# Edges from the clamped source are counted; eleven tiles of expert work move behind the edge loop

## The diff under test

A source index of N - 1 (6249) or above means the same row for every such edge. The change gives these edges, and those whose destination is dropped, an extra bit in the sort key (`SAME`), so that the sort puts them behind the others. A histogram by destination of the columns 576 to 800 of the sorted array is formed in `aggregate2`: one-hot matrices of the high and low part of the destination, multiplied on TensorE, 28 chunks of eight columns, one a step. `route` adds the count times the one row's weight and values to the sums. The edge loop shrinks from 99 to 76 steps, still two expert units a step, so it now holds 38 tiles; the 44 units of the other 11 tiles run in `route` on TensorE, ScalarE and VectorE, interleaved by a table of estimated costs with the gating and the reading back. Of the outputs 28 tiles go through DRAM (two a load now, three buffers), 13 stay in `y_keep`, and 8 are weighed straight from the matmul's result. The packing of the sort words moves from the end of `transform` into the first two steps of `aggregate2`. The core of the diff:

```diff
-STEPS = 2 * NT + 1
+STEPS = 76
 FI = STEPS // SETS
-TAIL = STEPS - FI * SETS
 FM = STEPS * ST
-
-KEEP = NT - NT // 4 * 3
-NOUT = NT - KEEP
+H0, H1 = 576, 800
+NHE = (H1 - H0) // HC
+assert FI * SETS == STEPS and NHE * HC == H1 - H0
+
+EP = 2
+FA = STEPS * EP // NE
+NOUT, KEEP = 28, 13
+NDIR = NT - NOUT - KEEP
 BITS = 13
+SAME = 1 << BITS
...
-        def words(step):
-
-            v = nc.vector
-            step(v.tensor_scalar(esrc_i, esrc_i, float(N - 1), None, ALU.min))
-            step(v.tensor_scalar(edst_i, edst_i, float((1 << BITS) - 1), None, ALU.min))
-            step(v.tensor_scalar(edst_i, edst_i, BITS, WORD, ALU.logical_shift_left, ALU.bitwise_or))
-            step(v.tensor_tensor(g["key"][0].bitcast(I32), edst_i, esrc_i, ALU.bitwise_or))
...
-            words(Chain(dve, t_words))
...
+        WORDS = 4
+        UNPACK = -(-(WORDS + sorter.before(sorter.CHANGES - 1) + 1) // PER)
+        COUNT = UNPACK + 3
+        assert COUNT + NHE < G2 - 1
...
+                step(v.scalar_tensor_tensor(same, dst, float(N), same, ALU.is_ge, ALU.max))
+                step(v.tensor_scalar(dst, dst, float(SAME - 1), None, ALU.min))
+                yield
+                step(v.scalar_tensor_tensor(dst, same, float(SAME), dst, ALU.mult, ALU.add))
+                step(v.tensor_scalar(dst, dst, BITS, WORD, ALU.logical_shift_left, ALU.bitwise_or))
...
+                counted, high = spare_i[:, H0:H1], ed["rel"].bitcast(I32)[:, 0:H1 - H0]
+                step(v.tensor_scalar(high, counted, 7, None, ALU.arith_shift_right))
+                step(v.tensor_scalar(g["dst_hi"][:, 0:H1 - H0], high, float(SAME // P), None, ALU.subtract))
+                step(v.tensor_scalar(counted, counted, P - 1, None, ALU.bitwise_and))
+                step(v.tensor_copy(g["dst_lo"][:, 0:H1 - H0], counted))
+                step(v.tensor_copy(iota_t[:, :, :], iota[:, :].unsqueeze(2).to_broadcast([P, P, HC])))
+                dve.sem_inc(hused, 2)
...
+            def count_onehots(n):
+                s = n % 2
+                dve.wait_ge(hused, n + 1)
+                for o, key, size in ((oh_lo[s], g["dst_lo"], P), (oh_hi[s], g["dst_hi"], NT)):
+                    last = v.tensor_tensor(o[:, :, :], iota_t[:, 0:size, :],
+                                           key[:, n * HC:(n + 1) * HC].unsqueeze(1).to_broadcast([P, size, HC]), ALU.is_equal)
+                last.then_inc(hoh, 1)
+
+            steps = itertools.chain(words(Chain(dve, s_words)), sorter.vector_steps(dve))
...
+                if 0 <= k - COUNT < NHE:
+                    count_onehots(k - COUNT)
...
+                n = k - COUNT
+                if 0 <= n < NHE:
+                    pe.wait_ge(hoh, n + 1)
+                    for t in range(HC):
+                        last = t_.matmul(ps_cnt[:, 0:NT], oh_lo[n % 2][:, :, t], oh_hi[n % 2][:, :, t],
+                                         start=(n == 0 and t == 0), stop=(n == NHE - 1 and t == HC - 1),
+                                         skip_group_check=True)
+                    last.then_inc(hused, 1)
...
-                with act.Fori(0, FI) as i:
+                with act.Fori(0, FI - 1) as i:
                     body(i)
-                body(FI, last=True)
+                body(FI - 1, last=True)
...
+    TG = 2
+    F = 3
     Q = NOUT // TG
     NX = (NE + 1) * D
+    U = (NT - FA) * NE
+    UK = (NOUT + KEEP - FA) * NE
...
+        def output():
+
+            n = done[0]
+            tile, e = FA + n // NE, n % NE
+            done[0] += 1
+            dve.wait_ge(r_ymm, n + 1)
+            if n < UK:
+                v.tensor_tensor(y_keep[:, tile - NOUT, e * D:(e + 1) * D], ps_y[n % 2][:, 0:D], b2[:, e, :],
+                                ALU.add).then_inc(r_y, 1)
+                return
+            if n > UK:
+                dve.wait_ge(r_dir, n - UK)
+            v.tensor_tensor(part[n % 2][:, :], ps_y[n % 2][:, 0:D], b2[:, e, :], ALU.add).then_inc(r_y, 1)
+            dve.wait_ge(r_y, n + 1)
+            x = x_late(tile - NOUT)
+            v.scalar_tensor_tensor(x, part[n % 2][:, :], gate[:, tile, e:e + 1], x, ALU.mult, ALU.add).then_inc(r_dir, 1)
+
+        def ask():
+            dve.sem_inc(r_act, 1)
+            asked[len(asked) + 1] = done[0]
...
+            step(v.tensor_tensor(same[:, :, :], same[:, :, :], node["cnt"][:, :].unsqueeze(2).to_broadcast([P, NT, HEADS]),
+                                 ALU.mult))
+            step(v.tensor_tensor(den[:, :, :], den[:, :, :], same[:, :, :], ALU.add))
+            yield 0.7
+            step(v.tensor_tensor(gt[:, :, :, :], same_row[:, HEADS:VAL].rearrange("p (h e) -> p h e", h=HEADS)
+                                 .unsqueeze(1).to_broadcast([P, NT, HEADS, NE]), bc(same[:, :, :]), ALU.mult))
+            yield 1.0
...
+        def combine():
+            for q in range(Q):
+                dve.wait_ge(r_in[q % F], (q // F + 1) * 16)
+                for e in range(NE):
+                    for a in range(TG):
+                        if e > 0:
+                            dve.wait_ge(r_add, q * (NE * TG) + (e - 1) * TG + a + 1)
+                        x = yx[q % F][:, a, NE * D:NX]
+                        v.scalar_tensor_tensor(x, yx[q % F][:, a, e * D:(e + 1) * D], gate[:, q * TG + a, e:e + 1], x,
+                                               ALU.mult, ALU.add).then_inc(r_add, 1)
+                        yield 0.55
+
+        spent = -8.0
+        for cost in gates():
+            spent += cost
+            if spent >= 3.4 and done[0] < UK:
+                output()
+                spent = 0.0
+        dve.wait_ge(r_xk, 48)
+        for cost in combine():
+            spent += cost
+            if spent >= 2.9 and done[0] < U:
+                output()
+                spent = 0.0
+        while done[0] < U:
+            output()
...
+            if q >= 1 and q - 1 + F < Q:
+                sp.wait_ge(r_out[(q - 1) % F], ((q - 1) // F + 1) * 16)
+                load(q - 1 + F)
+        for i in range(NDIR):
+            sp.wait_ge(r_dir, (i + 1) * NE)
+            t = NOUT + KEEP + i
+            rows = min(N - t * P, P)
+            sp.dma_start(out[t * P:t * P + rows, :], x_late(KEEP + i)[0:rows, :]).then_inc(r_dout, 16)
...
+        def gelu(n):
+            e = n % NE
+            act.wait_ge(r_h, n + 1)
+            if n >= 2:
+                act.wait_ge(r_ymm, n - 1)
+            for f in range(FC):
+                last = A.activation(hid[n % 2][:, f, :], ps_h[n % 2][:, f * P:(f + 1) * P], ACT.Gelu,
+                                    bias=b1[:, e * FC + f:e * FC + f + 1])
+            last.then_inc(r_hh, 1)
...
+        kept = None
+        for n in range(U):
+            gelu(n)
+            for i, before in asked.items():
+                if before + 1 == n:
+                    answer(i)
+                    if i == 4:
+                        kept = 0
+            if kept is not None and kept < KEEP:
+                weigh_kept(kept)
+                kept += 1
...
+        def up(n):
+            tile, e = FA + n // NE, n % NE
+            if n >= 2:
+                pe.wait_ge(r_hh, n - 1)
+            for f in range(FC):
+                for h in range(DC):
+                    last = mm(ps_h[n % 2][:, f * P:(f + 1) * P], w1[:, h, e, f * P:(f + 1) * P],
+                              xt[:, h, tile * P:(tile + 1) * P], start=(h == 0), stop=(h == DC - 1), skip_group_check=True)
+            last.then_inc(r_h, 1)
+
...
+        for i in range(4):
+            turn(i)
+        for n in range(U + 2):
+            if n < U:
+                up(n)
+            if n == 1:
+                for i in range(4, NB):
+                    turn(i)
+            if n >= 2:
+                down(n - 2)
```

More of the change, by code:

```diff
@@ L1097, in aggregate2 @@
         left_rel = sb("left_rel", [P, GT])
+        iota_t = sb("iota_t", [P, P, HC], BF16)
+        oh_lo = [sb(f"ohlo{s}", [P, P, HC], BF16) for s in range(2)]
+        oh_hi = [sb(f"ohhi{s}", [P, NT, HC], BF16) for s in range(2)]
         far_max = sb("far_max_e", [P, 2])
@@ L1714, in gat_edges @@
         y_keep = sb("y_keep", [P, KEEP, NE * D])
+        hid = [sb(f"ehid{s}", [P, FC, P]) for s in range(2)]
+        ps_h = [pb(f"ps_eh{s}") for s in range(2)]
+        ps_y = [pb(f"ps_ey{s}") for s in range(2)]
+        w1, w2, b1, b2 = (expert[n] for n in ("w1", "w2", "b1", "b2"))
         with ExitStack() as m:
-            w1, w2, b1, b2 = (expert[n] for n in ("w1", "w2", "b1", "b2"))
-            EP = 2
             W = PIECES * 2 * HEADS
@@ L1840, in body @@
                 def body(i, last=False):
-                    for s in range(TAIL if last else SETS):
+                    for s in range(SETS):
                         j = i * SETS + s
-                        if not last or s + 3 < TAIL:
+                        if not last or s + 3 < SETS:
                             act.wait_ge(S["row"], j + 1)
@@ L1847, in body @@
                             windows(j + 3, (s + 3) % SETS)
```

(106 more changed lines are left out.)

310 lines of the change are left out of this document (165 added, 145 removed).

## The program it belongs to

```python
x = x + gcn(gcn(layernorm(x)))            # 100,000 edges, 256 values each
x2 = layernorm(x)
h = (x2 @ W_gat).reshape(M, 4, 4)
src, dst = edge_index plus one self-loop per node     # drawn from 0..8191
e = leaky_relu(a_src[src] + a_dst[dst], 0.2)          # a gather clamps to node 6249
ee = exp(e - segment_max(e, dst)[dst])
denom = segment_sum(ee, dst)                          # dst >= 6250 is dropped
agg = segment_sum(h[src] * (ee / denom[dst]), dst) + b_gat
scores = layernorm(agg, ln_gamma, ln_beta).mean(heads)
g = softmax over the two highest of four scores
out = x + sum over e of g[e] * (gelu(x2 @ W1[e] + b1[e]) @ W2[e] + b2[e])
```

## Where the time went without the edit

| | value |
|---|---|
| median of three runs | 2730.28 us |
| the profiled execution, its own time | 2722.41 us |
| span of its trace | 2720.8 us |
| mean granted TensorE clock | 0.918 of full speed |
| busy: TensorE (matmul) | 2145.4 us, 79% |
| busy: GpSimd | 1823.2 us, 67% |
| busy: VectorE | 1532.3 us, 56% |
| busy: ScalarE | 1266.7 us, 47% |
| first and last gather of the edge loop start at | 1593.5 and 2583.4 us |

### Its profile

The page is one execution under the profiler, slowest core; times in us unless marked ns, Lnnn a source line. Parts: engine busy times, 40 slices in busy tenths (PEclk is TensorE's granted clock), DMA queues, the critical chain, the costliest instruction groups (busy, mean ns, idle before and its releaser), DMA issues. The chain is left out here.

```text
span 2720.8 us, 54901 instructions
## 1 busy us (share of the span) xinstructions
PE 2145.4 (79%) x16992; PEld 1985.0 (73%) x16992; DVE 1532.3 (56%) x4563; ACT 1266.7 (47%) x2934; POOL 1823.2 (67%) x1849
## 2 busy tenths in 40 slices
PE   6578798898897999996566938888888888888810
PEld 5567788888786999995556838777777777777710
DVE  8867665555445666667112645555555555545486
ACT  6333344344436333333332526666666666666621
POOL 6177777666652777777774047777777777777737
PEclk9998899999998999997877969999999999999955
DMA  3233435445445666655333352222222222111157
GB/s 106 95 98 100 149 110 185 147 141 175 149 147 171 188 193 184 192 184 156 105 105 98 126 26 37 36 35 37 36 35 35 36 36 37 21 9 10 9 202 266
DMA packets 194397, 285.89 MB, mean 105 GB/s; under 512 B 76934, under 2 KB 148036, under 8 KB 193092
## 3 DMA queue, kind: packets, MB, share of 16 engines
q0 software_dynamic: 74928, 150.04, 21.2%
q1 hardware_dynamic: 79720, 121.58, 14.3%
q10 hardware_dynamic: 39596, 12.35, 1.9%
HBM read 209.57 MB, written 74.25 MB: 104 GB/s over the span
## 5 line engine op out<-in xcount | busy, mean ns | idle before, releaser
L1788 POOL DMA_INDIRECT nrow<-node_tab,eidx x792 | 749.8, 947 | 264.0 <-issue 241.1
L773 PE MATMUL ps_agg<-oh,msg 128*128 128x128 f32 x3840 | 556.2, 307 | 170.4 <-DMA msg<-table,src_i 162.6
L773 PEld LDWEIGHTS ps_agg<-oh,msg 128*128 128x128 f32 x3840 | 530.8, 220 | 203.3 <-issue 158.4
L881 POOL DMA_INDIRECT msg<-table,src_i x488 | 479.5, 983 | 192.0 <-issue 143.5
L1184 POOL DMA_INDIRECT msg<-table,src_i x472 | 460.4, 975 | 205.1 <-issue 138.9
L2071 PE MATMUL ps_ey<-big,ehid 128*128 128x256 f32 x1568 | 382.2, 387 | 133.5 <-DVE y_keep L1947 133.5
L2071 PEld LDWEIGHTS ps_ey<-big,ehid 128*128 128x128 f32 x1568 | 284.9, 192 | 181.0 <-issue 116.8
L2063 PE MATMUL ps_eh<-agg,big 128*128 (+1 forms) x3136 | 393.6, 279 | 2.0 <-ACT ehid L1836 2.0
L2063 PEld LDWEIGHTS ps_eh<-agg,big 128*128 128x128 f32 x3136 | 374.7, 192 | 16.4 <-ACT ehid L1836 2.4
L848 ACT ACTIVATE oh<-iota,nrel 128x128 f32<-128x128 f32 x488 | 156.0, 391 | 402.0 <-PE ps_agg L773 395.0
L1156 ACT ACTIVATE oh<-iota,nrel 128x128 f32<-128x128 f32 x472 | 150.6, 390 | 365.8 <-PE ps_agg L773 359.5
(11 more groups left out here) (266 smaller groups left out, 3081.4 us busy)
## 6 DMA issues: line engine op xcount, KB each, us to landing
a_tab<-big SPq DMA_DIRECT2D x9, 3136.0 KB
big<-a_tab SPq DMA_DIRECT2D x63, 448.0 KB, 3.6
yx_dram<-y_keep SPq DMA_DIRECT2D x144, 128.0 KB
msg<-table,src_i POOLq DMA_INDIRECT x960, 2.9
nrow<-node_tab,eidx POOLq DMA_INDIRECT x792
table<-x_sb SPq DMA_DIRECT2D x14, 896.0 KB, 4.1
agg<-yx_dram SPq DMA_DIRECT2D x6, 1920.0 KB, 8.6
yx_dram<-x_sb SPq DMA_DIRECT2D x7, 896.0 KB, 4.1
```

The lines of the kernel that those rows point to most:

```text
L773: last = t_.matmul(ps[:, h * WIN:(h + 1) * WIN], msg[:, t, h * P:(h + 1) * P], oh[:, t, :], start=(t == 0), stop=(t == GT - 1), skip_group ...
L881: nc.gpsimd.indirect_dma_start(msg[s][:, t, :], None, g["table1"], bass.IndirectOffsetOnAxis(ap=g["src_i"][:, at:at + 1], axis=0)).then_in ...
L1788: nc.gpsimd.indirect_dma_start(nrow[s][:, t, :], None, node_tab, bass.IndirectOffsetOnAxis(ap=idx[s][:, t:t + 1], axis=0)).then_inc(done, 16)
```

## Measured

The edit saved 5.7% of the run time.

The changed kernel takes 2574.68 us (median of four runs, 2569.20 to 2581.75) against 2731.03 us before (four runs): a ratio of 0.9431, with a 95% interval of 0.9406 to 0.9455. That is 156 us less. The profiled execution took 2573.39 us, its trace spans 2571.4 us.

A forecast was written before the change was run, and what follows sets the result against it. The prediction took GpSimd's gathers to pace the edge loop and TensorE to become the bound in routing. Its terms summed as 2730 - 230 + 64 - 1 = 2563 us, between 2543 and 2590.

The forecast's parts named there:

- the loop gives back 230 us: Edge loop: 23 of 99 steps go, each staying at GpSimd's 10.0 us, so 230 us less.
- routing costs 64 us more: Routing stage behind the loop: 190 us expected where it takes about 126 us, +64 us.
- all the rest one us less: Outside loop and routing: the sum takes off 1 us; edge-word packing leaving the first transform, 2 or 3 us at most.
- a unit was priced at 3.93 us: Routing: one expert unit costs TensorE (259.4 + 251.2) / 130 = 3.93 us, so 44 take 173 us.
- a spread: Routing: VectorE's interleaving may hold TensorE up by 10 to 25 us; denser matmuls may give back as much.
- The lead and the tail: Routing: 8 us until the first units flow; 8 to 10 us for the last unit, its output and store.
- TensorE becomes the bound: Routing: TensorE's 44 units take 173 us against about 140 us for VectorE, so TensorE sets the stage.
- the second layer at nothing: Second layer: counting costs nothing, with VectorE busy 179 and TensorE 290 of 400 us.
- the 1 us expected of the shorter transform: End of the first transform: packing of edge words leaves it, worth 2 or 3 us at most; the sum takes 1.
- The rival: Routing: TensorE's clock stays at half, a unit takes 7.9 us, routing about 365 us, time 2740 us; given little chance.

## Afterwards

### Why the prediction was right, and where its terms were off

The forecast was 2563 us, in 2543 to 2590, from three terms: the loop gives back 230 us, routing costs 64 us more, all the rest one us less. The time was 2574.68 us, 156 us less than before where 167 were forecast. The two traces differ by 149.4 us; of the 17.6 us that this lacks, 12.7 lie ahead of the loop, where 11.7 us more were measured instead of one less, and 5.2 behind the loop's last gather, while the loop came out to 0.3 us. The traced execution before was itself 8.6 us faster than the median, so only part of what is lacking ahead of the loop is sure to be the change's.

**The main cause: 23 fewer steps of a loop that GpSimd paces, 230 us.** The forecast took a step at 10.0 us from GpSimd's gathers and their gaps, and said that TensorE's expert units beside them only use its room. From the first to the last gather the loop went from 989.9 to 759.6 us, 230.3 us less. With seven gathers a step instead of eight the loop fell to 8.75 us a step and the kernel to 2474.79 us; with half of the experts' first matmul left out in the loop, 1.8 us a step less for TensorE, it stayed at 762.8 us and the kernel at 2575.54. Counting edges instead of gathering them pays because each gather of 128 rows costs GpSimd 0.947 + 0.305 us; the mean was 947 ns with the repeated row among the rows and 946 without it.

**Routing: the right sum from two wrong parts.** The forecast said that routing grows from 126 to 190 us. Measured from the loop's last matmul to the end it grew from 126.1 to 192.0. But a unit was priced at 3.93 us, by adding the busy times of `up` and `down` in the loop. The two records overlap in the pipeline, so the sum counts the overlap twice; back to back a unit takes 3.51 us, before the change in the loop too, so 154 and not 173 us for 44. What made up for it is the part that the forecast gave only as a spread (10 to 25 us of hold-up by VectorE, as much given back by denser matmuls): from the first unit's start (2382.7 us) to the last one's end (2566.0) it is 183.3 us, 29 us more than the units need without a gap: 19 us of waits (12.2 for VectorE; 6.9 for ScalarE, 6.0 of them in one wait behind ScalarE's own waits for VectorE's gates), the rest transposes and short stretches at half clock. The lead and the tail were shorter too, 8.7 us in place of 17. That all this cancels to 2 us is luck. "TensorE becomes the bound" was half right. While VectorE gates and reads back, until about 2507 us, its weaving of outputs sets the pace; behind that 19 outputs are left, and nearly all come 3.51 us apart, TensorE's time. Two runs show it: with TensorE's units a quarter cheaper, 2.62 us, the stage lost 13 us and not 39; with an output after every four weighted adds instead of six, and nothing else changed, the kernel took 2561.68 us, 13 us less, and TensorE's waits for outputs went from 12.2 to 1.6 us.

**The term that was too small: the second layer at nothing.** The forecast put nothing down for the counting, since VectorE was busy only 179 of 400 us there and TensorE 290. That looked at the two engines that do the counting. The engine that sets the layer's pace is GpSimd, with 603.0 us from the first to the last of 472 gathers, of which it is busy for 460 and in issue gaps for 139, and its gathers get longer when they start beside VectorE's one-hots (1.11 us in the mean, against 0.95 for those that started ahead of them). The layer took 611.8 us after, with a mean gather of 994 ns instead of 975, and 609.9 to 612.4 in four other runs with the counting. Without the counting it was 607.8 us; with the one-hots but without the counting matmuls the 137 us in which the counting runs held the same 107 gathers as with both, against 110 before and without the counting. So some 3 to 4 us of the 8.8 are VectorE's one-hots. The rest lies ahead of the counting, where VectorE now packs the words and then sorts; that was read from one trace of the kernel before, and its cause was not tested by a run of its own and stays open. The Trainium skill, "SBUF — State Buffer", section "SBUF: two separate sides", has a rule that may bear on this: GpSimd and VectorE share a pair of ports, which VectorE uses in its two-port modes, or when it reads two inputs from SBUF while GpSimd's instruction reads SBUF too, and whichever instruction starts first keeps the other out until it ends. The trace agrees with it in part: a one-hot has two inputs in SBUF, and only the gathers that started during one were longer. But 23 of the 28 larger one-hots began during a gather, and they all took 0.68 us like the others; whether a port is the cause, no run here shows.

Of the 11.7 us ahead of the loop, then, 8.8 are the second layer's. Its first gather starts 1.2 us earlier, but in the other runs that share all up to there it starts 5.6 us later to 1.2 us earlier than before, so the 1 us expected of the shorter transform is not shown. The remaining 4.1 us lie between the layer's last gather and the loop's first, 127.3 us before and 131.4 after. In the other runs that share this stage it was 126.5 to 131.8 us, so this is no steady cost of the change.

**The rival did not come.** Its condition was that TensorE's clock stays at half throughout routing, so that a unit takes 7.9 us and the kernel 2740. The granted clock was 0.94 to 0.98 in routing, with TensorE busy for 80 to 94% of each of four stretches; at the start of that stage before it was 0.52, with TensorE busy 10 of 70 us. It shows in small, however: right behind TensorE's waits of 6.0 and 4.3 us the same records took twice as long for a few us, at a granted clock of 0.50.

### What to carry to other kernels

Before work is added where "there is room", ask which engine sets the pace of that stretch, and whether the addition slows that one, even if it runs on others: a gather engine at its limit lost 3 to 4 us to one-hots on VectorE, which was more than half idle. When work leaves a loop, take the step's price from the engine whose busy time and issue gaps fill it; taking away a little of each engine's work, one at a time, shows which that is. And when two engines are woven together by a table of estimated costs, measure the costs as they are in the woven stage: here an add was booked at 0.55 us and took 0.79 us of VectorE's time (31.4 us for 40) in one stretch and 0.42 (13.3 us for 32) in the next. Take such a price from start to start, not by adding up records: they overlap, and that is what made a unit 3.93 us in the forecast where it took 3.51.

### What the runs showed of the hardware that was not expected

The records of VectorE's weighted adds of 256 values last 480 ns while GpSimd is all but idle, but 844 ns in the mean while GpSimd adds up the kept tiles at the same time. VectorE's larger group after, 2420 to 2470 us (GpSimd busy 37 of 50 us), then 2475 to 2506 us (GpSimd all but idle):

```profile
L2346 DVE SCALAR_TENSOR_TENSOR agg<-agg,r_gate 128x256 f32<-128x256 f32 x40 | 31.4, 844 | 1.4 <-DMA agg<-yx_dram 1.2
```

```profile
L2346 DVE SCALAR_TENSOR_TENSOR agg<-agg,r_gate 128x256 f32<-128x256 f32 x32 | 13.3, 480 | 4.1 <-DMA agg<-yx_dram 4.1
```

One by one in that trace, the 67 adds that no add of GpSimd overlaps last 471 to 485 ns, and the 45 that one overlaps 467 to 1537 ns, 927 in the mean. With an output after every six adds this makes one output in about 5 us in the first of the two stretches, where TensorE could deliver one in 3.5. So part of the 13 us that an output after every four adds won back may have been lost to a neighbour on GpSimd, and not to VectorE's own work. That is read from the trace; no run here takes GpSimd's adds away.
